# Retention and a routed expert layer in one kernel: routing one-hots built another way, the bias and table work moved between engines, and another order for the closing sums

### What is the reference?

```python
xn = layernorm(x)                          # x: 1024 tokens of 256, as 2 sequences of 512
x = x + retention(xn) + moe(xn)

def retention(xn):                         # 8 heads of 32, decay per head, chunks of 32
    q, k, v = xn @ Wq + bq, xn @ Wk + bk, xn @ Wv + bv
    # per chunk: inner = ((q k^T) * D) v ; cross = (q * cross_scale) S
    # S = chunk_decay * S + (k * kv_scale)^T v ; out = inner + cross

def moe(xn):                               # 64 experts, 6 per token, width 176
    scores = softmax(xn @ gate_w.T)
    topk_w, topk_ids = top_k(scores, 6); topk_w = topk_w / (sum(topk_w) + 1e-20)
    routed = sum over chosen e of comb[t, e] * (silu(xn @ Wg[e]) * (xn @ Wu[e])) @ Wd[e]
    shared = (silu(xn @ Sg) * (xn @ Su)) @ Sd      # width 352
    return routed + shared
```

### What was edited?

The high one-hots become `tensor_scalar` with one token number per partition, in place of `scalar_tensor_tensor` with a 512-wide operand; which chunk a token lies in is told from the cumulative counts (`base`), added to the list afterwards. GpSimd builds two low one-hots in place of three, makes the places and starts the table's store before it clears `rows`, and adds the bias of two chunks ahead of the gathers; two others fall to VectorE inside the loop. TensorE has a PSUM bank for each query product and takes five key/value chunks ahead of the one-hot product. The counts for the extra tile move into the loop's first tiles, and `PLAN` begins two tiles later. In the last tiles there are two single products of the shared expert in place of three pairs. The closing sums are all on VectorE, mostly two chunks to an instruction, in buffers of their own, and the shared down products have banks of their own.

```diff
-LO_POOL = 3
-BIAS_POOL = 4
-POOL_SUMS = (2, 4)
+LO_POOL = 2
+BIAS_ACT = 4
+BIAS_POOL = 2
...
+            pool.wait_ge(scan_ready, 1)
+            G.tensor_tensor(tab[:, :, H + E:ROW], ..., ALU.subtract).then_inc(places_ready, 1)
...
-            pool.wait_ge(hot_ready, 2)
-            G.memset(rows[:], 0.0).then_inc(rows_zero, 1)
             pool.wait_ge(comb_ready, 1)
             pool.wait_ge(places_ready, 1)
             pool.dma_start(table_v[:, :, H:ROW], tab[:, :, H:ROW]).then_inc(sw_out, 16)
+            pool.wait_ge(hot_ready, 2)
+            G.memset(rows[:], 0.0).then_inc(rows_zero, 1)
+            pool.wait_ge(bias_in, 32)
+            for c in range(BIAS_POOL):
+                add_bias(c)
...
-            for b in range(8):
-                V.scalar_tensor_tensor(hi_hot[:, b, :, :].rearrange("p c e -> p (c e)"), hi_h[:],
-                                       float(b) - UNCHOSEN / 16, c_16("tok"), ALU.is_equal, ALU.mult)
+            def hot_hi(b):
+                V.tensor_scalar(hi_hot[:, b, :, :].rearrange("p c e -> p (c e)"), hi_h[:],
+                                float(b) - UNCHOSEN / 16, c_32("tok1"), ALU.is_equal, ALU.mult)
...
+            link(V.tensor_scalar(ahead_of[:].rearrange("p c e -> p (c e)"), ps[6][:], c_32("tok1"), float(P),
+                                 ALU.is_lt, ALU.mult))
+            link(V.tensor_reduce(base[:, 0, :], ahead_of[:].rearrange("p c e -> p e c"), AX, ALU.add))
...
+            V.tensor_tensor(gidx[:, 0:E], ps[4][:, 0:E], base[:, 2, :], ALU.add).then_inc(gidx_ready, 1)
...
-            for c in range(4):
+            for c in range(5):
                 kv_chunk(c)
             pe.wait_ge(hot_ready, 2)
...
-                if t == TILES - 2:
-                    shared_half(0, 0, shg_ps)
-                if t == TILES - 1:
-                    shared_half(0, 1, shu_ps)
                 tile_trans_act(t)
-            shared_half(1, 0, shg_ps)
+            shared_part(0, 0, 1).then_inc(shg_ps, 1)
             tile_down(TILES - 1)
...
-            for n, c in enumerate(POOL_SUMS):
-                part = part_sb[:, c % PARTS, :]
...
+            def sum_threes(first, n):
+                part = buffer_of(first, n)
+                for c in range(first, first + n):
+                    dve.wait_ge(parts_in[c], 16)
+                link(V.tensor_tensor(part[:, :, 0:3 * H], part[:, :, 0:3 * H], part[:, :, 3 * H:6 * H], ALU.add))
+            def sum_rest(first, n):
+                part, into = buffer_of(first, n), x_sb[:, first:first + n, :]
+                V.tensor_tensor(part[:, :, 0:H], part[:, :, 0:H], part[:, :, H:2 * H], ALU.add)
+                dve.wait_ge(o_sb, first + n)
+                link(V.tensor_tensor(into, into, part[:, :, 2 * H:3 * H], ALU.add))
+                V.tensor_tensor(into, into, part[:, :, 0:H], ALU.add).then_inc(summed, n)
```

More of the change, by code:

```diff
@@ L37 @@
 Y_BUFS = 8
-PARTS = 5
 BIG = 3.0e38
@@ L44 @@
 LOOP_PACE = 2
-LO_POOL = 3
-BIAS_POOL = 4
-LISTED_AT = 6
-POOL_SUMS = (2, 4)
+LO_POOL = 2
+BIAS_ACT = 4
+BIAS_POOL = 2
+LISTED_AT = 8
 C32 = {}
@@ L53 @@
 for _n, _w in (("ident", P), ("mask8", 8), ("iota_e", E), ("iota_s", P), ("ones_before", NC), ("causal", P),
-               ("kscale", H), ("qscale", NG * P), ("bdg", H)):
+               ("kscale", H), ("qscale", NG * P), ("bdg", H), ("tok1", 1)):
     C32[_n] = (_at, _at + _w)
@@ L60 @@
 _at = 0
-for _n, _w in (("tri", P), ("ones", P), ("place", 240), ("tok", NC * E), ("tokc", NC)):
+for _n, _w in (("tri", P), ("ones", P), ("place", 240), ("tokc", NC)):
     C16[_n] = (_at, _at + _w)
@@ L69 @@
     for _k, _p in ((0, "keys"), (2, "scores"), (4, "values0"), (6, "values1")):
-        PLAN[5 + 7 * _c + _k] = (_p, _c)
-    PLAN[3 + 7 * _c] = ("scaling", _c)
+        PLAN[7 + 7 * _c + _k] = (_p, _c)
+    PLAN[5 + 7 * _c] = ("scaling", _c)
 def states_before(c):
@@ L153, in build @@
         ov_hot = view(route, 2 * NE, NC, P, dt=f16)
+        ahead_of = view(route, 2 * LG, NC, E)
         rank_i = sb("rank_i", [P, NE], i32)
@@ L170, in build @@
         diag = sb("diag", [P, 8, 8, 8], f16)
-        slot_t = sb("slot_t", [P, E])
+        base = sb("base", [P, 3, E])
         gidx = sb("gidx", [P, TILES], i32)
@@ L197, in build @@
         w1_sb = view(w1_slab, 0, RING, W1C)
-        part_sb = view(w1_slab, 0, PARTS, TOPK * H)
+        pair_1, pair_2 = view(w1_slab, 0, 2, TOPK * H), view(w1_slab, 2 * TOPK * H, 2, TOPK * H)
+        part_0 = view(w1_slab, 4 * TOPK * H, 1, TOPK * H)
         with nc.sbuf_tensor("first_w2_slots", [P, FIRST_LOADS * W2C], f32), \
@@ L202, in build @@
             pass
-        w2_sb = sb("w2_ring", [P, RING, W2C])[0:F1]
+        w2_slab = slab("w2_ring", RING * W2C)
+        w2_sb = view(w2_slab, 0, RING, W2C)[0:F1]
+        pair_3, part_1 = view(w2_slab, 0, 2, TOPK * H), view(w2_slab, 2 * TOPK * H, 1, TOPK * H)
         sg = sb("sg", [P, 2, F])
@@ L231, in shared_out, with part_of @@
         def shared_out(c):
-            return (XT, AT, GU)[c % 3]
+            if c >= NC - 2:
+                return (Y, HEAD[0])[c % 2][:, 0:H]
+            return (XT, AT, GU)[c // 2][:, (c % 2) * H:(c % 2 + 1) * H]
+        def part_of(c):
+            if c < 2:
+                return (part_0, part_1)[c][:, 0, :]
+            return (pair_1, pair_2, pair_3)[c // 2 - 1][:, c % 2, :]
         x_in = [sem(f"x_in{n}") for n in range(4)]
@@ L247, in build @@
         hot_ready, diag_ps, diag_ready, slot_ps = sem("hot_ready"), sem("diag_ps"), sem("diag_ready"), sem("slot_ps")
-        digits_ready, counts_read, places_ready = sem("digits_ready"), sem("counts_read"), sem("places_ready")
+        digits_ready, places_ready = sem("digits_ready"), sem("places_ready")
+        scan_ready, base_ready = sem("scan_ready"), sem("base_ready")
         ov_ready = sem("ov_ready")
@@ L270, in build @@
         sho_ps, res_sb = sem("sho_ps"), sem("res_sb")
-        parts_in = [sem(f"parts_in{b}") for b in range(PARTS)]
-        pool_sum, summed_pool, summed_dve = sem("pool_sum"), sem("summed_pool"), sem("summed_dve")
+        parts_in = [sem(f"parts_in{c}") for c in range(NC)]
+        summed, out_added = sem("summed"), sem("out_added")
         out_done = sem("out_done")
@@ L355, in _ @@
                 sp.wait_ge(y_out[b], y_stored(b))
-            dve_sums = [c for c in range(NC) if c not in POOL_SUMS]
             for c in range(NC):
[L358 to L362, removed]
+                sp.dma_start(part_of(c), parts_v[:, c, :]).then_inc(parts_in[c], 16)
             for c in range(NC):
@@ L387, in _ @@
             G.tensor_tensor(exm[:], ex[:], chosen[:], ALU.mult).then_inc(exm_ready, 1)
+            pool.wait_ge(scan_ready, 1)
+            pool.wait_ge(c32_in, 16)
+            G.tensor_tensor(tab[:, :, H + E:ROW], rank_f[:].rearrange("p (c e) -> p c e", e=E),
+                            bc(c_32("ones_before"), [P, NC, E]), ALU.subtract).then_inc(places_ready, 1)
             pool.wait_ge(digits_ready, 1)
@@ L393, in _, with add_bias @@
             ins.then_inc(hot_ready, 1)
+            def add_bias(c):
+                pool.wait_ge(kv_sb, c + 1)
+                G.tensor_tensor(kv[:, c, :], kv[:, c, :], bkv_sb[:], ALU.add).then_inc(kvb_ready, 1)
             pool.wait_ge(share_ready, 1)
@@ L420, in scatter @@
                     bounds_check=T * TOPK - 1, oob_is_err=False).then_inc(y_out[b], 16)
[L422 to L428, removed]
             pool.wait_ge(gidx_ready, 1)
@@ L498, in _ @@
                 act_e.wait_ge(q_ps, n + 1)
-                nc.scalar.activation(qT[:, n // 2, (n % 2) * 512:(n % 2 + 1) * 512], ps[n % 2][:], ACT.Identity,
+                nc.scalar.activation(qT[:, n // 2, (n % 2) * 512:(n % 2 + 1) * 512], ps[n][:], ACT.Identity,
                                      bias=bq_sb[:, n // 2:n // 2 + 1]).then_inc(q_sb, 1)
@@ L545, in evac_keys @@
                 nc.scalar.copy(kT[:, c % 2, :], KEYS[:, 0:H]).then_inc(kT_sb, 1)
-            for c in range(BIAS_POOL):
+            for c in range(BIAS_ACT):
+                if c == BIAS_ACT - 1:
+                    split_w(0)
                 act_e.wait_ge(kv_ps, c + 1)
                 nc.scalar.copy(kv[:, c, :], ps[c % 4][:]).then_inc(kv_sb, 1)
-            split_w(0)
             split_w(1)
@@ L643, in _ @@
             dve.wait_ge(chosen_ready, 1)
+            V.tensor_tensor_scan(rank_f[:], ov_ones[:, 0:1].to_broadcast([P, NE]),
+                                 chosen[:].rearrange("p c e -> p (c e)"), 0.0, ALU.mult, ALU.add).then_inc(scan_ready, 1)
             dve.wait_ge(rank_ps, 1)
@@ L662, in _, with hot_lo @@
-            link(V.reciprocal(sm[:, 3, :], sm[:, 1, :]))
+            dve.wait_ge(c32_in, 16)
+            def hot_hi(b):
+                V.tensor_scalar(hi_hot[:, b, :, :].rearrange("p c e -> p (c e)"), hi_h[:],
+                                float(b) - UNCHOSEN / 16, c_32("tok1"), ALU.is_equal, ALU.mult)
+            def hot_lo(a):
```

(172 more changed lines are left out.)

14 lines of the change are left out of this document (2 added, 12 removed).

### What did one profiled run look like?

How to read it: one execution, slowest core, us unless ns; L and a number is a source line. 1 busy time by engine, 2 the same in 40 slices (tenths; PEclk the granted TensorE clock), 3 DMA queues, 4 the chain that set the end, 5 groups by cost and what they waited for, 6 DMA issues and landing times.

```text
span 277.0 us, 5490 instructions
## 1 busy us (share of the span) xinstructions
PE 252.4 (91%) x1562; PEld 210.2 (76%) x1562; DVE 191.1 (69%) x493; ACT 146.1 (53%) x389; POOL 175.4 (63%) x160
## 2 busy tenths in 40 slices
PE   8987785499999999999999999999999999998685
PEld 6753573388889899899899899899998996445444
DVE  4767966379877686867766867876867572039955
ACT  1378600157766757666766767657577663310000
POOL 1195557787777877877777877778777724206600
PEclk9999979669999999999999999999999999999989
DMA  6898420499899999999999889999999721079712
GB/s 217 299 323 251 135 77 12 118 313 297 280 285 261 292 281 298 273 300 271 275 286 266 289 278 278 302 294 288 284 293 269 242 94 45 16 263 414 270 38 77
DMA packets 29410, 65.38 MB, mean 236 GB/s; under 512 B 5958, under 2 KB 9088, under 8 KB 29380
## 3 DMA queue, kind: packets, MB, share of 16 engines
q1 hardware_dynamic: 21684, 47.70, 54.5%
q0 software_dynamic: 7696, 17.33, 21.0%
HBM read 59.42 MB, written 11.14 MB: 255 GB/s over the span
## 4 chain that ended last, share of the span: by engine, by line
PE 71%; DVE 5%; issue 4%; DMA 4%; ACT 1%; POOL 0%; DVEq 0%; POOLq 0%; SPq 0%; ACTq 0%
PE ps L1037 24%; PE ps L1055 10%; PE ps L1056 10%; PE ps L1044 6%; PE ps L1025 5%; PE ps L1123 5%; PE ps L1064 4%; PE ps L1079 3%; PE ps L1109 2%; DVE w_ring L911 2%; DMA w_ring<-parts 2%; DMA digits<-table,gidx 1%; DVE w_ring L910 1%; PE ps L1092 1%; PE ps L1119 1%
## 5 line engine op out<-in xcount | busy, mean ns | idle before, releaser
L417 POOL DMA_INDIRECT parts<-tab_slab,sidx x65 | 72.7, 1119 | 32.8 <-ACT tab_slab L532 14.8
L1037 PE MATMUL ps<-w_split,xT_both 128*128 128x352 f32 x390 | 81.5, 346 | 1.8 <-ACT xT_both L514 1.1
L408 POOL DMA_INDIRECT digits<-table,gidx x65 | 68.6, 1055 | 20.0 <-issue 18.4
L1037 PEld LDWEIGHTS ps<-w_split,xT_both 128*128 128x128 f32 x390 | 63.6, 195 | 3.7 <-issue 3.2
L711 DVE TENSOR_TENSOR w_split<-w_ring,w_split 128x704 fp32r<-128x704 f32 x65 | 57.7, 888 | 0.1
L723 DVE SCALAR_TENSOR_TENSOR act<-ps,digits,sg 128x176 f32<-128x176 f32 x64 | 25.6, 401 | 45.9 <-ACT sg L520 44.9
L508 ACT CAST w_split<-w_ring 128x704 fp32r<-128x704 f32 x65 | 50.8, 783 | 0.0
L532 ACT COPY tab_slab<-ps 128x256 f32<-128x256 f32 x65 | 24.2, 372 | 32.9 <-PE ps L1056 32.9
L1055 PE MATMUL ps<-w_ring,aT 96*128 96x256 f32 x130 | 38.9, 380 | 0.5 <-ACT aT L526 0.5
L1056 PE MATMUL ps<-w_ring,aT 80*128 80x256 f32 x130 | 38.8, 379 | 0.0
L526 ACT COPY aT<-ps 96x256 f32<-96x256 f32 x65 | 24.0, 370 | 25.7 <-PE ps L1044 25.4
(11 more groups left out here) (153 smaller groups left out, 324.0 us busy)
## 6 DMA issues: line engine op xcount, KB each, us to landing
w_ring<-in_w SPq DMA_DIRECT2D x65, 352.0 KB, 3.9
w_ring<-in_w SPq DMA_DIRECT2D x65, 192.0 KB, 5.3
w_ring<-parts SPq DMA_DIRECT2D x8, 768.0 KB, 6.5
digits<-table,gidx POOLq DMA_INDIRECT x65, 5.5
parts<-tab_slab,sidx POOLq DMA_INDIRECT x65, 5.5
x_sb<-in_x SPq DMA_DIRECT2D x4, 256.0 KB, 3.1
table<-tab_slab POOLq DMA_DIRECT2D x1, 1024.0 KB, 10.8
out<-x_sb SPq DMA_DIRECT2D x8, 128.0 KB, 1.7
```

What stands on the lines that cost most here:

```text
L408: pool.indirect_dma_start(out=rows[:, r, :], out_offset=None, in_=table, in_offset=bass.IndirectOffsetOnAxis(ap=gidx[:, t:t + 1], axis=0), ...
L417: pool.indirect_dma_start(out=parts, out_offset=bass.IndirectOffsetOnAxis(ap=sidx[:, t:t + 1], axis=0), in_=y[:, b, :], in_offset=None, bo ...
L1037: ins = mm(bank[:, 0:2 * F], rr(a[:, h * P:(h + 1) * P]), rr(b[:, h * 2 * F:(h + 1) * 2 * F]), start=(n == 0 and h == 0), stop=(n == 2 and ...
```

### How long did it take before?

| what | value |
|---|---|
| median of the runs | 280.14 us |
| the profiled execution's own time | 278.81 us |
| span in the profile | 277.0 us |
| PE / DVE / ACT / POOL busy | 91% / 69% / 53% / 63% |
| granted TensorE clock in 40 to 60 us | 0.75 |
| granted TensorE clock in 80 to 228 us | 1.00, PE busy 148.0 of 148.0 us |
| PE idle ahead of the loop's first transposes | 6.3 us, released by the first gather |
| bias of four chunks on POOL (line 424) | from 42.98 us, 5.14 us |
| clearing of `rows` on POOL (line 398), behind the last one-hot | from 35.79 us, 2.66 us |
| DVE's last operation | starts at 273.91 us |

### Did it help?

The edit saved 5.3% of the run time.

The changed kernel takes 264.71 us (median; 263.69 to 266.79) against 279.72 us before in the same comparison: a ratio of 0.9471 (95% interval 0.94 to 0.9542), about 15 us less. The profiled execution took 263.69 us, with a span of 261.9 us against 277.0. The changed kernel's four runs stand in two pairs, 263.69 and 263.71 us at a mean granted clock of 0.987 and 265.71 and 266.79 at 0.981, so differences of one or two microseconds between medians are read here together with the traces.

A forecast was written before the change was run, and what follows sets the result against it. The opening's chain to the first gather was taken to set the loop's start and so its end, with VectorE's sums bounding the tail. 280.1 less 9, 2.5 and 3.5 gave about 265 us, range 258 to 273.

The forecast's parts named there:

- an earlier start of the loop: In the opening: the first gather starts near 38.5 to 40 us, not at 48.29, gaining 8 to 9.5 us.
- TensorE's clock in the first tiles: Ahead of the loop: the idle 6.3 us nearly vanish, and with them the low clock, giving back 2 to 3 us.
- the tail: After the loop: smaller fillers bring the last down copy some 3 us sooner, VectorE's sums then bound; 3.5 us gained.
- The one-hots: In the opening: eight high one-hots cost about 2.2 us instead of 6.14; VectorE is done near 32 us, not 35.7.
- The way to a slower kernel: Opening and tail: 0.77 us one-hots, a longer list chain and VectorE's sums alone give near 283 us; chance of slower 0.02.

### Why was the prediction right, and where its terms were not?

The time was forecast at 265 us and measured at 264.71. The forecast took 9 us off for an earlier start of the loop, 2.5 for TensorE's clock in the first tiles and 3.5 for the tail. The traces show 8.3, nothing and 6.8. The first term was right; that the other two missed by about as much in opposite directions is luck.

**The main cause: the loop starts 8.3 us earlier, because GpSimd's own chain to the first gather is shorter.** The prediction said 8 to 9.5 us, with the gather at 38.5 to 40 us; it started at 40.13 instead of 48.29 us, and the first transposes at 43.30 instead of 51.62. From the end of the low one-hots to the gather were 12.6 us before and 5.8 us after. Before, the clearing, the start of the table's store, its landing and four biases stood one behind the other; after, the store starts beneath VectorE's one-hots and lands beneath the clearing and the biases, and two biases are left on GpSimd. With the store put back behind the clearing alone, the gather started 4.7 us later, at 44.81 us, and the kernel took 268.22 us, 3.5 more than the changed one. With the old one-hots alone, the gather came 1.70 us later. The two biases fewer are 2.25 us by their durations (5.14 against 2.89 us), which no run isolated. These microseconds reach the end: from the first transposes to the end of the last down product it is 184.13 us in the changed kernel and 184.19 with the new tail on the old opening.

**The one-hots: right direction, mis-sized.** They were priced at 0.28 us each, as the low ones, with VectorE done near 32 us. They took 0.60 us on average (0.34 to 1.21), and began 1.32 us later than before; 0.84 us of that is a shift ahead of them that took 1.26 us in place of 0.42, beside work that the change moved to GpSimd, which the prediction left out. VectorE was done at 34.38 us, 1.35 us sooner than before. GpSimd works beside them here; how much of the 0.60 us is owed to that was not tried.

**The clock: the step that failed.** The prediction held that, with TensorE's wait of 6.3 us ahead of the loop nearly gone, the low clock of the first tiles would go too and give back 2.5 us. The wait fell to 1.8 us, but the granted clock still went down to 1.2 GHz near 44 us, and the first two gate and up products took 2.10 us as before. From the first transposes to the end of the last down product the loop is 4.3 us shorter, but by its end none of that is the clock's: with the fillers alone put back between the last tiles it is 188.44 us, exactly as in the kernel before. The price itself was near the mark. With six products of zeros, which nobody reads, placed in TensorE's waits ahead of the first tiles, the clock stayed at 2.4 GHz, the same stretch was 1.9 us shorter in the trace and the kernel took 262.98 us (ratio to before 0.9429, 0.9363 to 0.9494, against 0.9471, 0.94 to 0.9542; the intervals overlap). That the change would collect it was wrong.

**The tail: right direction, but undersized.** It was put at 3.5 us. With the fillers it is 6.8 in the traces, and the kernel before with the new tail alone took 273.8 us against 279.69, 5.9 less. The fillers are about 3 of them: with the three half units put back between the last tiles the kernel took 267.61 us, 2.9 more than the changed one, although TensorE does the same work. The forecast counted that, and left half a microsecond for the rest. The rest is about 3 us, and it is not GpSimd's absence: with two chunks' sums back on GpSimd the kernel took 263.6 us, no slower than the changed one. What the trace of before shows there is a wait of TensorE of 2.6 us for a PSUM bank, and behind it the granted clock at 0.50 for about 3.4 us, which by estimate costs 1.7; the changed kernel has neither. The adds of two chunks at once are shorter too (512 columns at 0.69 us in place of two of 0.42). None of these was tried alone, so their shares stay open.

**The way to a slower kernel.** The prediction's case for a slower kernel needed one-hots of 0.77 us and a longer chain to the token list. The one-hots came about two thirds of the way to that price, the list stood at 38.99 us instead of 41.98, and GpSimd, not the list, released the gather.

### What carries over to other kernels?

Follow the engine that issues the first transfer of a loop: its own chores (a clearing, a store and its landing, a few adds) delay the whole loop when they stand one behind the other, though its busy share looks harmless. Start a store that somebody will wait for as early as its data stand, and put the chores beneath its landing. At the end, send off the data that come back by a round trip first and keep independent products for the time of the trip. Price an operation by a row of its own form, and not by the cheapest of its kind. And when work moves across the border of a stretch, put it back alone before the rest of the difference is given to another cause: here the loop's last 0.9 us looked like the clock's and went with the fillers.

### What did the runs show of the hardware that was not expected?

A wait of 1.8 us on TensorE was followed by a fall of the granted clock in the changed kernel, from about 44 to 50.6 us. In the profiled execution with the old one-hots, TensorE waited as long (1.81 us) in the same place, and the clock stayed at 1.00 from 40 to 65 us. In the tail it is the same: behind a wait of 1.9 us ahead of the last 24 products the clock stayed at 1.00 in the changed kernel (5.45 us), and fell in the profiled execution with the table's store put back behind the clearing (7.13 us). The length of the last wait alone doesn't tell whether the clock falls; what does was not tried.

An add of VectorE that met a running GpSimd add was not slowed in proportion: started 0.13 us after GpSimd's, of 3.43 us, it ended 0.5 us after that one's end (3.84 us instead of 0.69). That is from the run with two chunks' sums back on GpSimd. In the changed kernel's opening a shift, which took 0.42 us in the kernel before, lasted 1.26 us beside GpSimd's subtraction of 1.22. Of the SBUF ports that VectorE and GpSimd share, the Trainium skill says on the page "SBUF — State Buffer", section "SBUF: two separate sides": "The shared pair is an **exclusive lock**, not a bandwidth split"; these rows agree: the add ended 0.5 us and the shift 0.3 us behind the GpSimd instruction that had started ahead of them.
